# Cross attention with exponentials over two PSUM banks, three banks for row maxima, and two key pieces reduced through a difference

**Profile.** How to read it: one execution, slowest core, us unless ns; L and a number is a source line. 1 busy time by engine, 2 the same in 40 slices (tenths; PEclk the granted TensorE clock), 3 DMA queues, 4 the chain that set the end, 5 groups by cost and what they waited for, 6 DMA issues and landing times. The chain is left out here.

```text
span 948.5 us, 17927 instructions
## 1 busy us (share of the span) xinstructions
PE 838.0 (88%) x7058; PEld 369.9 (39%) x7058; DVE 722.0 (76%) x1368; ACT 652.2 (69%) x1170; POOL 200.3 (21%) x263
## 2 busy tenths in 40 slices
PE   5698988999889789999999999999999999757665
PEld 2355565556556323323222322232232222235453
DVE  2645754554443889999999999999999994759973
ACT  1122441331223399999999999999999999946786
POOL 2420223000000000032233213330101000550664
PEclk9899999999999799999999999999999999969998
DMA  8000000000000100000000000000000000000002
GB/s 286 22 23 1 1 2 1 0 1 1 1 0 1 72 19 2 2 2 1 2 2 2 2 2 2 2 2 2 2 2 2 2 2 1 2 0 1 1 12 78
DMA packets 8561, 13.29 MB, mean 14 GB/s; under 512 B 989, under 2 KB 6814, under 8 KB 8222
## 3 DMA queue, kind: packets, MB, share of 16 engines
q1 hardware_dynamic: 8334, 11.36, 3.5%
q10 hardware_dynamic: 144, 0.79, 0.3%
HBM read 9.92 MB, written 2.10 MB: 13 GB/s over the span
## 5 line engine op out<-in xcount | busy, mean ns | idle before, releaser
L1311 ACT ACTIVATE xprobs<-xs_ps 128x512 f32<-128x512 f32 x805 | 428.3, 596 | 25.5 <-PE xs_ps L1452 12.2
L1339 DVE TENSOR_REDUCE part_max<-m_ps 128x1 f32<-128x512 f32 x704 | 426.8, 680 | 12.9 <-PE m_ps L1428 10.9
L1463 PE MATMUL xo_ps<-xprobs,values_sb 128*32 128x256 f32 (+1 forms) x3328 | 269.1, 394 | 15.4 <-ACT outT L1287 6.8
L1452 PE MATMUL xs_ps<-q_feats,key_feats 52*128 52x512 f16 x805 | 242.1, 385 | 5.4 <-ACT xprobs L1311 3.9
L1428 PE MATMUL m_ps<-key_feats,q_feats 50*128 50x512 f16 x704 | 215.7, 384 | 0.0
L1463 PEld LDWEIGHTS xo_ps<-xprobs,values_sb 128*32 128x32 f32 (+1 forms) x3328 | 67.5, 108 | 153.8 <-ACT xprobs L1311 129.7
L1452 PEld LDWEIGHTS xs_ps<-q_feats,key_feats 52*128 52x128 f16 x805 | 53.3, 94 | 174.6 <-ACT xprobs L1311 140.1
L528 ACT ACTIVATE probsT<-tp 128x512 f32<-128x512 f32 (+3 forms) x43 | 23.4, 544 | 133.0 <-PE tp L928 133.0
L942 PE MATMUL o_ps<-v_sb,probsT 128*128 128x256 f32 x302 | 78.5, 386 | 3.2 <-DVE x_sb L768 3.2
L942 PEld LDWEIGHTS o_ps<-v_sb,probsT 128*128 128x128 f32 x302 | 52.9, 190 | 14.9 <-issue 6.7
L761 DVE TENSOR_REDUCE neg_row<-s_ps 128x1 f32<-128x129 f32 (+15 forms) x16 | 20.6, 1290 | 45.4 <-PE s_ps L920 45.4
(11 more groups left out here) (251 smaller groups left out, 1069.5 us busy)
## 6 DMA issues: line engine op xcount, KB each, us to landing
x_sb<-x_dram SPq DMA_DIRECT2D x4, 512.0 KB, 8.5
out_dram<-x_sb SPq DMA_DIRECT2D x8, 256.0 KB, 2.1
ctx_sb<-ctx_in_dram SPq DMA_DIRECT2D x1, 1536.0 KB
cos_sb<-cos_dram SPq DMA_DIRECT2D x4, 256.0 KB, 5.0
sin_sb<-sin_dram SPq DMA_DIRECT2D x4, 256.0 KB, 5.4
q_feats<-max_rows SPq DMA_DIRECT2D x64, 2.0 KB
w1f<-w_dram SPq DMA_DIRECT2D x1, 1024.0 KB, 5.7
w2f<-w_dram SPq DMA_DIRECT2D x1, 1024.0 KB, 7.8
```

What stands on the lines that cost most here:

```text
L1311: nc.scalar.activation(probs[n % 2][0:keys, h, :], score_bank(r, k, h)[0:keys, :], ACT.Exp, scale=1.0 / GAIN).then_inc(exps_done, 1)
L1339: nc.vector.tensor_reduce(parts[:, t, h, c:c + 1], bank[:], AX.X, ALU.max).then_inc(max_read, 1)
L1452: nc.tensor.matmul(score_bank(r, k, h)[0:keys, :], key_feats[half, (r % GROUPS * HG + h) // 2, k * P:k * P + keys], q_feats[r % GROUPS][ha ...
L1463: last = nc.tensor.matmul(o_ps[h * 32:(h + 1) * 32, cols], values_sb[0:keys, k, g * HG + h, :], probs[n % 2][0:keys, h, cols], start=k == ...
```

**Old kernel.**

| | before |
|---|---|
| median of 3 runs | 951.49 us (950.39 to 951.82) |
| the profiled execution | 950.49 us, span 948.5 us |
| mean granted TensorE clock | 0.972 |
| TensorE busy | 838.0 us (88%) |
| VectorE busy | 722.0 us (76%) |
| ScalarE busy | 652.2 us (69%) |
| GpSimd busy | 200.3 us (21%) |
| from 480 to 520 us: TensorE, VectorE, ScalarE busy | 39.22, 39.42, 38.50 of 40 us |

**Task.**

```python
q = heads(layernorm(x) @ Wq.T + bq)      # 16 heads, width 16
k = heads(ctx @ Wk.T + bk)
v = heads(ctx @ Wv.T + bv)
scores = einsum('bhqw,bhkw->bhqk', q, k) / sqrt(16) - 10000.0 * (1.0 - mask)
p = softmax(scores, axis=-1)             # over 1601 keys
x = x + einsum('bhqk,bhkw->bhqw', p, v)
```

**Change tried.** Scores of two heads go into one tile of two banks, of which there are two, and one activation takes the exponentials of both. Features, rows and output transposes move from the ring of maxima into these score tiles, and the ring has 3 banks. For maxima of rounds 2 to 15, the last of the four query tiles of every head no longer reduces its first two key pieces one by one. TensorE forms the difference of piece 1 and piece 0 (piece 1 with the keys, then piece 0 accumulated with negated keys) for two heads into a score tile, ScalarE writes its positive part to SBUF, and VectorE adds that to piece 0 and takes the maximum in one instruction: max(a, b) = a + max(b - a, 0). Two such differences are made in each round, and 48 units remain of 52. GpSimd negates the keys once. The last round uses the same two score tiles as the others.

```diff
@@ -970,8 +970,7 @@
 FEATS_STEP = STEPS - 7
 FINISH_STEP = STEPS - 5
 MAX_STEP = STEPS - 3
-SB = 3
-MB = 4
+MB = 3
...
+FIRST_PAIRED = 2
+PAIR = -1
+PAIR_TILE = QT - 1
+PAIR_SLOT = {2: 1, 5: 0, 9: 3, 12: 2}
+DIFF_SLOT = {0: 0, 7: 1}
+
+
+def paired_units():
+
+    lists = []
+    for half in range(2):
+        mine = []
+        for pair in range(HG // 2):
+            mine += [(2 * pair + half, t, c) for t in range(QT) for c in range(0 if t != PAIR_TILE else 2, WIDE)] + [(2 * pair + half, None, WIDE)]
+        lists.append(mine)
+    slots = []
+    for k in range(STEPS):
+        paired = PAIR_SLOT.get(k)
+        order = (1, 0, 1, 0) if paired is None else (1, 0, 1, None) if paired % 2 else (None, 0, 1, 0)
+        last = max(n for n, half in enumerate(order) if half is not None)
+        slots.append([None if half is None else (paired, PAIR_TILE, PAIR) if paired is not None and n == last else lists[half].pop(0)
+                      for n, half in enumerate(order)])
+    assert not lists[0] and not lists[1]
+    return slots
+
+
+PAIRED = paired_units()
+FLAT_PAIRED = [unit for slot in PAIRED for unit in slot if unit]
+NMAX_PAIRED = len(FLAT_PAIRED)
+
+
...
+def slot_of(r, k):
+
+    ahead, slot = (2, k - FINISH_STEP - 1) if k > FINISH_STEP else (1, k + STEPS - 1 - FINISH_STEP)
+    return r + ahead, slot
+
+
 def units_of(r, k):
 
-    ahead, slot = (2, k - FINISH_STEP - 1) if k > FINISH_STEP else (1, k + STEPS - 1 - FINISH_STEP)
-    if r + ahead >= ROUNDS:
-        return 0, []
-    return r + ahead, list(range(FIRST[slot], FIRST[slot + 1]))
+    target, slot = slot_of(r, k)
+    if target >= ROUNDS:
+        return 0, [None] * HG
+    if target < FIRST_PAIRED:
+        return target, list(range(FIRST[slot], FIRST[slot + 1]))
+    j = sum(unit is not None for s in PAIRED[:slot] for unit in s)
+    js = []
+    for unit in PAIRED[slot]:
+        js.append(None if unit is None else j)
+        j += unit is not None
+    return target, js
+
+
+def diff_of(r, k):
+
+    target, slot = slot_of(r, k)
+    if FIRST_PAIRED <= target < ROUNDS and slot in DIFF_SLOT:
+        return target, DIFF_SLOT[slot]
+    return None
+
+
...
+class ScoreSlots:
+
+
+    def __init__(self):
+        self.number, self.reads = {}, []
+        count = {"pair": 0, "diff": 0, "feats": 2, "rows": 1, "out": 0}
+
+        def use(kind, *which):
+            self.number[(kind,) + which] = len(self.reads)
+            count[kind] += 1
+            self.reads.append((kind, count[kind]))
+
+        for r in range(ROUNDS):
+            for k in range(STEPS):
+                for pair in range(HG // 2):
+                    use("pair", r, k, pair)
+                if diff_of(r, k):
+                    use("diff", *diff_of(r, k))
+                event = event_of(r, k)
+                if event and event[0] != "wsum":
+                    use(*event)
+        use("out", ROUNDS - 1)
+
+    def slot(self, *which):
+        return self.number[which] % 2
+
+    def before(self, *which):
+
+        n = self.number[which]
+        return self.reads[n - 2] if n >= 2 else None
+
+
...
+        keys_negated = area.place("keys_negated", [P, PAIRS, BANK], FP16)
+        excess = [area.place(f"excess{i}", [P, 2, BANK]) for i in range(2)]
         wabs = area.place("wabs", [P, 2])
-        s_ps = [ps(st, f"xs_ps{i}", [P, BANK]) for i in range(SB)]
+        s_ps = [ps(st, f"xs_ps{i}", [P, 2, BANK]) for i in range(2)]
         m_ps = [ps(st, f"m_ps{i}", [P, BANK]) for i in range(MB)]
         o_ps = ps(st, "xo_ps", [P, BANK])
-        ring = Ring()
-        out_bank = ring.bank("out", ROUNDS - 1)
-        last_banks = [m_ps[i] for i in range(MB) if i != out_bank] + s_ps
-        LB = len(last_banks)
-
-        def score_bank(r, k, h):
-
-            if r == ROUNDS - 1:
-                return last_banks[(k * HG + h) % LB]
-            return s_ps[((r * STEPS + k) * HG + h) % SB]
-
+        ring, slots = Ring(), ScoreSlots()
...
+                if r == 0:
+                    for a in range(0, PAIRS, 2):
+                        nc.gpsimd.tensor_scalar(keys_negated[:, a:a + 2, :], key_feats[:, a:a + 2, 0:BANK], -1.0, None, ALU.mult).then_inc(negated, 1)
...
+            def relu(r, pair):
+
+                n = diff_number(r, pair)
+                act.wait_ge(diffs_full, n + 1)
+                if n >= 2:
+                    act.wait_ge(max_read, maxes_before(r - 1, max(PAIR_UNIT[2 * pair], PAIR_UNIT[2 * pair + 1]) + 1))
+                nc.scalar.activation(excess[n % 2][:], s_ps[slots.slot("diff", r, pair)][:], ACT.Relu).then_inc(excess_ready, 1)
...
-                    for h in range(HG):
-                        act.wait_ge(scores_ready, n * HG + h + 1)
-                        nc.scalar.activation(probs[n % 2][0:keys, h, :], score_bank(r, k, h)[0:keys, :], ACT.Exp,
+                    for pair in range(HG // 2):
+                        act.wait_ge(scores_ready, n * HG + 2 * pair + 2)
+                        nc.scalar.activation(probs[n % 2][0:keys, 2 * pair:2 * pair + 2, :], s_ps[slots.slot("pair", r, k, pair)][0:keys, :, :], ACT.Exp,
                                              scale=1.0 / GAIN).then_inc(exps_done, 1)
+                    if diff_of(r, k):
+                        relu(*diff_of(r, k))
...
+                    if c == PAIR:
+                        over = excess[diff_number(r, h // 2) % 2][:, h % 2, :]
+                        dve.wait_ge(excess_ready, diff_number(r, h // 2) + 1)
+                        nc.vector.tensor_tensor_reduce(over, bank[:], over, 1.0, MASKED, ALU.add, ALU.max, parts[:, t, h, 0:1]).then_inc(max_read, 1)
+                    elif c < WIDE:
                         nc.vector.tensor_reduce(parts[:, t, h, c:c + 1], bank[:], AX.X, ALU.max).then_inc(max_read, 1)
...
+            def score_slot(*which):
+
+                last_use = slots.before(*which)
+                if last_use:
+                    pe.wait_ge(freed[last_use[0]], last_use[1])
+                return s_ps[slots.slot(*which)]
+
...
+            def differences(r, pair):
+
+                to = score_slot("diff", r, pair)
+                pe.wait_ge(negated, PAIRS // 2)
+                for keys, first in ((key_feats[:, :, BANK:2 * BANK], True), (keys_negated, False)):
+                    for h in (1, 0):
+                        half = slice(h * HALF_ROWS, h * HALF_ROWS + C_ROW)
+                        queries = q_feats[r % GROUPS][half, pair, PAIR_TILE * P:(PAIR_TILE + 1) * P]
+                        last = nc.tensor.matmul(to[:, h, :], queries, keys[half, (r % GROUPS * HG) // 2 + pair, :], start=first, stop=not first)
+                last.then_inc(diffs_full, 1)
+
...
             def score(r, k, h):
-                keys, i = keys_in(k), (r * STEPS + k) * HG + h
-                if r == ROUNDS - 1:
-                    use = k * HG + h
-                    if use >= LB - SB:
-                        pe.wait_ge(exps_done, r * STEPS * HG + max(use + 1 - LB, 0))
-                elif i >= SB:
-                    pe.wait_ge(exps_done, i + 1 - SB)
+                keys = keys_in(k)
+                to = score_slot("pair", r, k, h // 2) if h % 2 else s_ps[slots.slot("pair", r, k, h // 2)]
                 half = slice(h % 2 * HALF_ROWS, h % 2 * HALF_ROWS + ROWS)
-                nc.tensor.matmul(score_bank(r, k, h)[0:keys, :], key_feats[half, (r % GROUPS * HG + h) // 2, k * P:k * P + keys],
+                nc.tensor.matmul(to[0:keys, h % 2, :], key_feats[half, (r % GROUPS * HG + h) // 2, k * P:k * P + keys],
                                  q_feats[r % GROUPS][half, h // 2, :], start=True, stop=True).then_inc(scores_ready, 1)
...
-                    for h in range(HG):
-                        score(r, k, h)
-                        maxes(js[h:h + 1], target)
-                        if h == 1:
+                    for pair in range(HG // 2):
+                        score(r, k, 2 * pair + 1)
+                        score(r, k, 2 * pair)
+                        maxes(js[2 * pair:2 * pair + 2], target)
+                        if pair == 0:
                             earlier(r, k, 0)
+                    if diff_of(r, k):
+                        differences(*diff_of(r, k))
```

More of the change, by code:

```diff
@@ new lines, with maxes_in, unit_at, maxes_before @@
+PAIRED = paired_units()
+FLAT_PAIRED = [unit for slot in PAIRED for unit in slot if unit]
+NMAX_PAIRED = len(FLAT_PAIRED)
+def maxes_in(r):
+    return NMAX_PAIRED if r >= FIRST_PAIRED else NMAX
+def unit_at(r, j):
+    return (FLAT_PAIRED if r >= FIRST_PAIRED else FLAT)[j]
+def maxes_before(r, j=0):
+    return sum(maxes_in(i) for i in range(r)) + j
+def slot_of(r, k):
+    ahead, slot = (2, k - FINISH_STEP - 1) if k > FINISH_STEP else (1, k + STEPS - 1 - FINISH_STEP)
+    return r + ahead, slot
@@ L999, in event_of, with diff_number @@
+PAIR_UNIT = {h: FLAT_PAIRED.index((h, PAIR_TILE, PAIR)) for h in range(HG)}
+NDIFF = len(DIFF_SLOT)
+def diff_number(r, pair):
+    return (r - FIRST_PAIRED) * NDIFF + pair
```

(64 more changed lines are left out.)

**After the run.** Slower: a run takes 2.2% more time than it did.

| | before | after |
|---|---|---|
| median | 951.54 us (950.39 to 951.82, 4 runs) | 972.38 us (971.76 to 973.75, 4 runs) |
| ratio | | 1.0223 (95%: 1.0206 to 1.0241), slower |
| profiled span | 948.5 us | 970.0 us |
| 480 to 760 us: TensorE, VectorE, ScalarE busy, of 280 us | 273.14, 274.79, 268.85 | 275.16, 250.09, 259.82 |
| mean granted TensorE clock | 0.972 | 0.972 |

What follows compares the result with a forecast made beforehand. TensorE was taken to set the pace: 0.9 + 1.0 - 0.4 = 1.5 us at most in each of 14 rounds, cut to 0.9, or 12 us, less 2.5 in the last round, giving 961 us, range 940 to 976.

Steps and rivals of the forecast that it cites:

- both mechanisms in the rounds: Rounds of cross attention: eight difference products add 0.9 us to TensorE, and three banks make TensorE wait on VectorE, 1.5 us.
- TensorE as the limit: Cross attention's 320 us window: value products follow each other every 1.11 us, half a step, whatever the other engines do.
- The rival: Cross attention: 1.11 us is a loop through ScalarE's single exponentials; wide ones save 1.2 us a round, 932 us; faster 0.25.
- What differences cost TensorE: Each round: eight difference products, in pairs on opposite halves of the array, add 0.9 us; dropped maxima save nothing.
- Bank waits: Three banks: VectorE's 1.2 us binds in about 18 of 26 half steps, 1.5 us a round, some 0.5 won back.
- the discount: 14 rounds: of at most 1.5 us net loss a round, perhaps a third hidden; say 0.9, or 12 us.
- The last round: Last round of cross attention: ScalarE alone bounds it, so wide exponentials give back 2.5 us.

**Why the prediction was right on the direction and wrong on the size.**

The forecast was 961 us with 940 to 976, slower with a chance of 0.70; 972.38 us was measured. The direction and both mechanisms in the rounds were right. The forecast move, 9.5 us, was less than half of the 20.8 measured. Between the two profiled spans, which differ by 21.5 us, the forecast fell short in four places: 4.1 us in the 14 rounds between the start and the last (12 forecast, 16.1 measured), 3.3 up to the copy of output rows in round 1 (nothing forecast), 2.9 in the last round (2.5 gained forecast, 0.4 lost measured) and 1.7 behind cross attention (nothing forecast).

**Main cause.** The score tiles of two banks for wide exponentials leave three PSUM banks instead of four for row maxima. VectorE needs 1.19 to 1.20 us for the two reductions of a half step (the scores, maxima and value products of two heads in a step), TensorE's own work there takes 1.11 us. With four banks TensorE runs ahead and VectorE catches up at the interruptions (transposes, tails); with three the second maxima product of a half step waits for the first reduction of the half step before. The new layout without any difference stood at 970.85 us, 19.3 us above the kernel before, with a round of 32.38 us instead of 31.17. It is VectorE's pace that costs there: with the differences out of the changed kernel it took 963.56 us, and 948.60 with VectorE's reductions reading half of their columns as well, 15.0 us less; in the kernel before, with four banks, the same short reductions gave 3.2 us (951.98 to 948.78). Taking one bank from the kernel before, and nothing else, brought it to 968.65 us; part of that is its transposes, which use the ring there and no longer do after the change. The pairing is there to relieve VectorE, and does, but its eight added products a round cost TensorE as much: 972.38 us. The new layout with a fourth bank would need nine banks and was not run.

The Trainium skill, "PSUM — Partial Sum Buffer", section "PSUM: the matmul accumulator", describes PSUM as 8 banks of 2 KiB in each partition; that is the budget which the layout before (3 + 4 + 1) and the one after (2 x 2 + 3 + 1) both use up.

**TensorE as the limit: right.** The prediction read it from value products 1.11 us apart. The rival, that this pace is a loop through narrow exponentials which wide ones would free (932 us), fell: with wide ones and VectorE's reductions halved, plain half steps still took 1.11 us. With the reductions halved the kernel before gained 3.2 us only.

**What differences cost TensorE: right.** Forecast 0.9 us a round for the eight added products; the half steps with a difference took 1.60 us against 1.11, twice a round, 0.98 us. Dropping one of two neighbouring maxima products saved nothing, as said: a half step with one maxima product still takes 1.11 us.

**Bank waits: right in kind, too large a term with the differences there.** The forecast was 1.5 us a round for waits with three banks, less 0.5 regained at interruptions, less 0.4 of the waits of before that fall away, so 0.6 net. Measured, VectorE's share of a round with differences is 0.37 us (32.45 against 32.08 with its reductions halved), and 0.80 us without them (31.86 against 31.06).

**The step that failed in the rounds: the discount.** The terms summed to 1.5 us a round, and the prediction then took "perhaps a third of it" as hidden and went on with 0.9, without a row to show what would hide it (a third off 1.5 leaves 1.0). Measured is 1.28, nearly the sum: 16.1 us over the 14 rounds, where the forecast had 12.

**The last round: wrong.** It makes no maxima, and the forecast gave back 2.5 us there, 0.1 for each pair of exponentials, because "ScalarE alone bounds it". It went from 28.26 to 28.70 us instead. The saving a pair is not there. In the kernel before, narrow exponentials followed each other 0.53 us apart, 1.07 a pair (12 from 822.41 to 828.81):

```profile
822.41 1.76 ACT L1311 ACTIVATE xprobs<-m_ps 128x512 f32<-128x512 f32 x3
824.07 1.57 ACT L1311 ACTIVATE xprobs<-xs_ps 128x512 f32<-128x512 f32 x3
825.71 1.57 ACT L1311 ACTIVATE xprobs<-m_ps 128x512 f32<-128x512 f32 x3
827.16 1.77 ACT L1311 ACTIVATE xprobs<-xs_ps 128x512 f32<-128x512 f32 x3
828.81 1.77 ACT L1311 ACTIVATE xprobs<-m_ps 65x512 f32<-65x512 f32 x3
```

In the changed kernel with halved reductions, wide ones followed each other 1.05 us apart:

```profile
831.83 10.44 ACT L1427 ACTIVATE xprobs<-xs_ps 128x1024 f32<-128x1024 f32 x10 [0.59 <-PE xs_ps L1595]
```

Elsewhere three of them took 2.85 us, 0.92 apart, so ScalarE alone does not bound this round.

At best the last round got 0.3 us shorter: 27.94 to 28.00 us in three of the four other profiled kernels with the new layout. The rest is the clock. ScalarE stops in this round for a square root (two loads of a table of 1.28 us each), TensorE waits, and its granted clock then falls. Kernel after, timeline, then two stretches (busy us of PE, PEld, DVE, ACT and POOL, then the granted clock):

```profile
835.52 0.61 PE L1595 MATMUL xs_ps<-q_feats,key_feats 52*128 52x512 f16 x2 [2.33 <-ACT xprobs L1427]
...
838.12 1.02 ACT L1427 ACTIVATE xprobs<-xs_ps 128x1024 f32<-128x1024 f32 x1 [0.82 <-PE xs_ps L1595]
...
839.53 1.08 PE L1606 MATMUL xo_ps<-xprobs,values_sb 128*32 128x256 f32 x8
839.73 1.02 ACT L1427 ACTIVATE xprobs<-xs_ps 128x1024 f32<-128x1024 f32 x1 [0.59 <-PE xs_ps L1595]
```

```profile
836.00:840.00 4.00, 3.70 (x30) 0.81 (x28) 3.82 (x14) 2.59 (x4) 2.73 (x5) 0.50 0.02 4
840.00:844.00 4.00, 4.00 (x40) 0.91 (x32) 3.83 (x9) 3.16 (x4) 2.91 (x3) 0.74 0.00 0
```

At 0.50 of its clock, which is 1.2 GHz, the value products take 1.08 us instead of 0.64, and now the exponentials wait for scores. The kernel before had its dip there too (0.69 from 816 to 820 us, 0.88 in the next four), a shorter one. The fewer buffers for scores, two tiles of two banks instead of six single banks, do not decide that. Over the 10 us that begin 10 us behind the copy which opens the last round, the mean granted clock was 0.83 in the kernel before and also, with the same two tiles, in the three kernels whose last round took 27.94 to 28.00 us. It was 0.66 in the kernel after and in the changed kernel without differences (29.27 us), and 0.66 in the kernel before with three banks (29.61 us). Why it differs was not tested, and each of these is one execution.

The saving in an instruction's own duration was real. The Trainium skill, "ScalarE: Activation LUTs", section "Step-by-step: what each stage is for", gives 0.833 ns an element whatever the function; the trace agrees, with 1026 - 597 = 429 ns for 512 more columns, 0.84 ns each. Only the part of an instruction that doesn't depend on its width is saved.

**The start: missed.** The new kernel lost 3.3 us up to its copy of output rows in round 1, which the prediction had no term for. The first 0.6 of it lies ahead of cross attention, whose first score product starts at 327.01 us instead of 326.39. From that product to the copy it took 44.7 us instead of 42.0, and this is VectorE's queue again, where the maxima of round 1 begin with no bank filled ahead: with VectorE's reductions halved it took 42.2 us in the new layout, with three banks in the kernel before 45.3. Without negated keys and differences in the new layout it was still 44.5, so GpSimd's 11.0 us of negation is not what delays it. Of the first microseconds of cross attention in the kernel after (timeline):

```profile
328.38 0.39 PE L1565 MATMUL m_ps<-key_feats,q_feats 50*128 50x512 f16 x1 [0.35 <-DVE part_max L1463]
...
329.58 0.39 PE L1565 MATMUL m_ps<-key_feats,q_feats 50*128 50x512 f16 x1 [0.21 <-DVE part_max L1463]
329.89 0.93 PE L1606 MATMUL xo_ps<-xprobs,values_sb 128*32 128x256 f32 x8
...
331.72 1.08 PE L1606 MATMUL xo_ps<-xprobs,values_sb 128*32 128x256 f32 x8
```

TensorE waits for single banks, and from 329.89 on two groups of value products take 0.93 and 1.08 us, at a lower granted clock (0.76 from 328 to 332 us); in the kernel before they took 0.64 at that point. The lower clock there is not needed for the loss: the new layout without differences kept 0.64 us there and lost as much.

**What stays open.** The part behind cross attention took 116.6 us instead of 114.9 with the same instructions. It ranged from 114.9 to 117.5 us over all these traces, one execution each, and no run here explains it. Nor does one say why the granted clock stayed low for longer in the last round of some kernels.

**What to carry to other kernels.**

When two engines hand each other banks at nearly the same pace, the depth of the ring can be worth as much as the work: count which unit's release each product waits for before giving a bank away, and compare the two engines' times for that stretch, not their shares of the round. Work moved from the second-busiest engine to the one that sets the pace is not relief, even if the totals look balanced; first find the pace that no other engine can change, as the run with the suspected engine made fast does. A sum worked out from rows is not to be cut by a share that no row shows, and a saving in an instruction's duration is no saving in time before the distance between two of them is shown to shrink.

**What the runs showed of the hardware.**

Two costs that each alone held 14 to 15 us (eight more products a round for TensorE; VectorE's full reductions with three banks) held 23.8 us together; the likely reason is that TensorE's added products gave VectorE time to catch up. VectorE's add-and-maximum of 512 columns, one of its operands in PSUM and one in SBUF, took 682 ns, as long as a plain reduction of the same columns (684 ns), followed by a separate read of its accumulator of 85 ns. Where one of two neighbouring maxima products was dropped, no time was saved: 1.11 us a half step with one or with two.
